# Gated linear attention of layer 0: the second 128 queries meet the first 128 keys through a decayed state

**Profile.** The page is one execution under the profiler, slowest core; times in us unless marked ns, Lnnn a source line. Parts: engine busy times, 40 slices in busy tenths (PEclk is TensorE's granted clock), DMA queues, the critical chain, the costliest instruction groups (busy, mean ns, idle before and its releaser), DMA issues.

```text
span 698.4 us, 14965 instructions
## 1 busy us (share of the span) xinstructions
PE 646.4 (93%) x4747; PEld 549.3 (79%) x4747; DVE 476.9 (68%) x1391; ACT 358.4 (51%) x883; POOL 262.6 (38%) x401
## 2 busy tenths in 40 slices
PE   5789999999999999999999999998999998899990
PEld 4767777777777777788788888887888887599980
DVE  5545555656565656578877877789998886267764
ACT  3766565665656565654323233226676762265550
POOL 4223324242424242423200000035757776356560
PEclk9999999999999999999999999999999999999995
DMA  9145535352534252322000000000322401222225
GB/s 318 36 181 129 149 73 135 71 133 63 134 75 130 73 132 70 94 51 91 19 20 23 23 23 23 23 5 1 99 89 84 140 17 36 57 67 70 73 55 188
DMA packets 46254, 57.09 MB, mean 82 GB/s; under 512 B 3688, under 2 KB 39944, under 8 KB 44024
## 3 DMA queue, kind: packets, MB, share of 16 engines
q1 hardware_dynamic: 43928, 51.73, 26.7%
q0 software_dynamic: 2272, 4.69, 2.0%
HBM read 37.79 MB, written 15.47 MB: 76 GB/s over the span
## 4 chain that ended last, share of the span: by engine, by line
PE 66%; DVE 15%; ACT 8%; issue 5%; DMA 2%; POOL 1%; ACTq 0%; DVEq 0%; SPq 0%; POOLq 0%
PE bank L1849 65%; ACT DB L1026 3%; DVE QM L1612 1%; ACT Q L997 1%; DVE QE L1613 1%; DVE XH L1588 1%; POOL expert_rows L851 1%; ACT SQ L1039 1%; DVE PB L1363 1%; DMA OT<-wmod 1%; PE bank L2014 1%; DVE XH L1266 1%; PE bank L2324 1%; DVE TMP L1388 1%; DVE ACC L1520 1%
## 5 line engine op out<-in xcount | busy, mean ns | idle before, releaser
L1363 DVE TENSOR_TENSOR PB<-bank,DB 128x512 f32<-128x512 f32 x96 | 61.8, 685 | 75.4 <-PE bank L1849 71.8
L1849 PE MATMUL bank<-HTB,WAH 128*128 128x256 f32 x512 | 103.3, 297 | 5.3 <-ACT Q L997 3.9
L1849 PEld LDWEIGHTS bank<-HTB,WAH 128*128 128x128 f32 x512 | 79.4, 190 | 22.3 <-issue 7.6
L1096 ACT ACTIVATE SIL<-bank 128x512 f32<-128x512 f32 x68 | 40.7, 598 | 104.7 <-PE bank L1849 104.7
L1026 ACT ACTIVATE DB<-NR,NC 128x256 f32<-128x256 f32 (+1 forms) x256 | 93.4, 446 | 0.2 <-DVE PB L1363 0.2
L1849 PE MATMUL bank<-HT,FWH 128*128 128x512 f32 x272 | 90.9, 415 | 0.0
L1520 DVE SCALAR_TENSOR_TENSOR ACC<-bank,COMB,ACC 128x128 f32<-128x128 f32 x256 | 72.0, 343 | 11.2 <-PE bank L1849 7.3
L1849 PEld LDWEIGHTS bank<-FW,HB 128*128 128x128 f32 x544 | 70.8, 191 | 8.5 <-DVE HB L1532 2.6
L1849 PE MATMUL bank<-FW,HB 128*128 128x128 f32 x544 | 72.0, 275 | 1.9 <-DVE HB L1532 1.9
L1849 PE MATMUL bank<-HTB,WAL 128*128 128x256 f32 x256 | 72.3, 283 | 0.0
L718 POOL TENSOR_TENSOR FWL<-FW,FWH 128x256 fp32r<-128x256 f32 x17 | 12.4, 734 | 138.0 <-ACT FWH L991 138.0
(11 more groups left out here) (257 smaller groups left out, 1394.1 us busy)
## 6 DMA issues: line engine op xcount, KB each, us to landing
NR<-decay_scratch SPq DMA_DIRECT2D x16, 1024.0 KB, 6.1
expert_rows<-FILL SPq DMA_DIRECT2D x16, 585.0 KB, 8.9
WALL<-w_ffn SPq DMA_DIRECT2D x8, 514.0 KB, 4.4
HTB<-HT SPq DMA_DIRECT2D x12, 256.0 KB, 2.5
XB<-expert_rows SPq DMA_DIRECT2D x39, 65.0 KB, 1.9
FW<-w_ffn SPq DMA_DIRECT2D x17, 128.0 KB, 2.1
YK<-result_rows SPq DMA_DIRECT2D x4, 512.0 KB, 5.2
FW<-w_ffn SPq DMA_DIRECT2D x17, 64.0 KB, 1.9
```

The lines of the kernel that those rows point to most:

```text
L1096: nc.scalar.activation(SIL[:, k, :], bank[k][:, :], ACT.Silu).then_inc(emptied[k], 1)
L1363: nc.vector.tensor_tensor(PB[:, par, e, :], bank[first + e][:, :], DB[:, par, e, :], ALU.mult).then_inc(emptied[first + e], 1)
L1849: return nc.tensor.matmul(out_, lhsT, rhs, start=start, stop=stop, **kw)
```

**Timings so far.**

| what | before |
|---|---|
| median of three runs | 700.33 us |
| the profiled execution, its time | 700.11 us |
| its span | 698.4 us |
| TensorE matmuls busy | 646.4 us (93%) |
| VectorE, ScalarE, GpSimd busy | 476.9, 358.4, 262.6 us |
| TensorE busy from 200 to 280 us | 78.59 of 80 us |
| in the same stretch VectorE, ScalarE, GpSimd | 47.77, 49.68, 27.58 us |

**Computes.**

```python
def step(s, inp):                     # over the 256 tokens of a batch
    qi, ki, vi, gi = inp
    s = jnp.exp(gi)[:, :, None, None] * s + ki[..., :, None] * vi[..., None, :]
    o = jnp.einsum('bhk,bhkv->bhv', qi, s)
    return (s, o)
...
log_decay = -jax.nn.softplus(x @ Wd.T + bd)
gate = jax.nn.sigmoid((x @ Wg.T).reshape(b, s, H, DH))
k_gated = k * gate
out = _gla_scan(q, k_gated, v, log_decay)
out = out * jax.lax.rsqrt(jnp.mean(out * out, -1, keepdims=True) + eps) * norm_w
out = out * jax.nn.sigmoid(x @ Wog.T)
return out @ Wo.T
```

**Modification.** The first 128 keys now meet only the first 128 queries as scores, for all eight heads in one step, so a half has two steps of scores, decays, mask, weighing and outputs, each of eight 128x128 tiles. The sums N start anew at token 128. What the first 128 tokens give the second 128 goes through a state per head. TensorE transposes the keys (bank 0), VectorE multiplies them by the decay to token 127 (KW), TensorE forms keys times values for pairs of heads (bank 1), ScalarE copies the two diagonal 64x64 blocks into BD, whose other blocks stay zero, GpSimd multiplies the second 128 queries by their decay from token 127 (QG, loaded broadcast through a scratch in memory, as NR is), and TensorE adds BD times these queries to banks 4 and 5. The last half loses its second pair of score banks and four filler matmuls.

```diff
@@ TensorE, the sums N
-                for c in range(t + 1):
-                    a = mm(bank[b_][:, P * t:P * t + P], Z[:, c, :, :]..., TRI[:, P * (t - c):P * (t - c) + P], c == 0, c == t)
+                mm(bank[b_][:, P * t:P * t + P], Z[:, t, :, :]..., TRI[:, 0:P], True, True)
...
+            mm(bank[b_][:, 0:P], TRL, Z[:, 0, :, :].rearrange("p b h -> p (b h)"), True, True).then_inc(filled[b_], 1)
@@ TensorE
-            def scores(m, kind, hh, first=2, at=None):
...
-                            a = mm(bank[first + e][:, S * n:S * n + S], KG[r, hh, j, 0:P], Q[r, hh, j, :], True, True)
...
-                            a = mm(bank[first + e][:, P * n:P * n + P], KG[r, hh, n, P:S], Q[r, hh, n, P:S], True, True)
+            def scores(n, p, hh):
+                for e in range(2):
+                    pe.wait_ge(emptied[2 + e], 2 * n + (base1[2 + e] + p))
+                for x_ in range(4):
+                    for e in range(2):
+                        r = slice(DH * e, DH * e + DH)
+                        a = mm(bank[2 + e][:, P * x_:P * x_ + P], KG[r, hh, x_, P * p:P * p + P], Q[r, hh, x_, P * p:P * p + P],
+                               True, True)
...
+            def turn_keys(n, hh):
+                pe.wait_ge(emptied[0], n + base1[0])
+                for j in range(4):
+                    a = nc.tensor.transpose(bank[0][:, P * j:P * j + P], KG[:, hh, j, 0:P], IDN[:, :])
+                a.then_inc(filled[0], 1)
+            def states(n, hh):
+                pe.wait_ge(emptied[0], n + (base1[0] + 1))
+                pe.wait_ge(emptied[1], n + base1[1])
+                for j in range(4):
+                    a = mm(bank[1][:, P * j:P * j + P], pair_of(KW, j), V[:, hh, 0, P * j:P * j + P], True, True)
+                a.then_inc(filled[1], 1)
+            def carried_outputs(n, hh):
+                pe.wait_ge(emptied[1], n + (base1[1] + 1))
+                pe.wait_ge(s_qc, n + 1)
+                for j in range(4):
+                    c = S * (j % 2) + P
+                    mm(bank[4 + j // 2][:, c:c + P], pair_of(BD, j), Q[:, hh, j, P:S], False, True, skip_group_check=True)
@@ TensorE, a half
                 for p in range(3):
-                    scores(3 * n + p, p, hh)
+                    if p < 2:
+                        scores(n, p, hh)
+                    if p == 0:
+                        turn_keys(n, hh)
+                    if p == 1:
+                        states(n, hh)
...                 (square sums, output projection, projections, as before)
-                    outputs(n, 3 * n + p, p, hh, (hh + p) % 2)
+                    if p == 1:
+                        carried_outputs(n, hh)
+                    if p < 2:
+                        outputs(n, p, hh)
@@ ScalarE, a half
+                decays(2 * n + 1, 1, hh, b, 0, 2 * at_least + 1)
                 for p in range(3):
-                    if p < 2:
-                        decays(3 * n + (p + 1), p + 1, ...)
-                    elif at_least < 15:
-                        decays(3 * n + 3, 0, 1 - hh, ...)
+                    if p == 1 and at_least < 15:
+                        decays(2 * n + 2, 0, 1 - hh, b + hh, 16 * (b + hh) + 16, 2 * at_least + 2)
+                    if p == 1:
+                        carried_state(n)
@@ ScalarE
+            def carried_state(n):
+                act.wait_ge(filled[1], n + (base1[1] + 1))
+                c = bank[1][:, :].rearrange("p (v j n) -> p v j n", v=2, n=P)
+                s = BD.rearrange("p v (j n) -> p v j n", n=P)
+                nc.scalar.activation(s[0:DH, :, :, 0:DH], c[0:DH, :, :, 0:DH], ACT.Copy)
+                nc.scalar.activation(s[DH:P, :, :, DH:P], c[DH:P, :, :, DH:P], ACT.Copy).then_inc(emptied[1], 1)
@@ GpSimd, at the end of its half
+            def carry_queries(n, hh, loads):
+                pool.wait_ge(s_cr[hh], loads)
+                pool.wait_ge(filled[3], 2 * n + (base1[3] + 2))
+                nc.gpsimd.tensor_tensor(Q[:, hh, :, P:S], Q[:, hh, :, P:S], QG[:, hh, :, :], ALU.mult).then_inc(s_qc, 1)
@@ VectorE, after the first weighing of a half
+            def weigh_keys(n, hh, b):
+                dve.wait_ge(filled[0], n + (base1[0] + 1))
+                dve.wait_ge(filled[1], n + base1[1])
+                nc.vector.tensor_tensor(
+                    KW.rearrange("p v t (h d) -> p v (t h) d", d=DH),
+                    bank[0][:, :].rearrange("p (v h d) -> p v h d", v=2, d=DH),
+                    KD[:, bass.ds(b, 1), HALF * hh:HALF * hh + HALF]... .to_broadcast([P, 2, HALF // 2, DH]), ALU.mult).then_inc(emptied[0], 1)
@@ SyncE
+            def load_carries(b, hh):
+                for k in range(2):
+                    sp.dma_start(QG[DH * k:DH * k + DH, hh, :, :], carry_scratch....partition_broadcast(DH)).then_inc(s_cr[hh], 16)
...
                     load_nr(b + 1, hh)
+                    sp.wait_ge(s_qc, n + 1)
+                    load_carries(b + 1, hh)
@@ TensorE, the last half
-            scores(46, 1, 1, 0, base1[0])
-            keep_busy(U, rt, 4, TRI[:, :])
...
+            states(15, 1)
             route(15, U, 0, 0, misc_of("gate_w"), E0)
-            outputs(15, 47, 2, 1, 1, 2, base1[2] + 46)
+            carried_outputs(15, 1)
+            outputs(15, 1, 1)
```

**Outcome.** The kernel now needs 4.3% more time.

The changed kernel took 730.97 us (729.88 to 732.34, four runs) against 700.65 us before: ratio 1.043, 95% interval 1.041 to 1.046. It is slower, as forecast, but by 30 us where 11 were forecast, and outside the range.

The account below looks back on a forecast made before the run. The prediction took TensorE as the limit, busy 78.59 of 80 us. It added 3 us of TensorE work, 8 us of stall, 1 us at the start and an even tail, and forecast 711 us, range 701 to 723.

Parts of the forecast that it names:

- ScalarE's extra stall: Start of each half: eight decay tiles, 2.44 us for 1.70, ahead of the Q eviction; about 0.5 us per half, 8 us.
- the tail: End of the kernel: loses four filler matmuls but gains a serial chain; about even.
- the earlier squares: ScalarE's squares no longer wait for a last output step; in the faster case (about 697 us, chance 0.13) they absorb longer decays.
- TensorE's work: Each half: 2.2 us of steps go, 2.4 us of transposes, state and carried matmuls come; about 0.2 us, 3 us in all.
- may be late for the carried matmuls in even halves: Even halves: GpSimd's multiplication of the queries may come late for TensorE's carried matmuls; no size given.
- the start: Before the loop: gains a small round trip through memory, about 1 us.

**Why the prediction was wrong.**

The direction was right, and so was the reason named for it, ScalarE at the start of a half. The size was wrong by a factor of almost three: 30 us measured (730.97 us), 11 forecast (711 us, range 701 to 723). The prediction's own terms, 3 + 8 + 1 us and nothing for the tail, add to 12 us and so to 712 us. Two steps failed most: ScalarE's extra stall, put at 8 us, measured 14.8 us, and the tail, put at about even, measured 8.8 us.

**The main cause.** The change took away the last output step of each half, 1.02 us of TensorE work that had covered ScalarE's evictions, and put 2.44 us of decays in place of 1.70 us at the head of the next half. At the head of an odd half ScalarE's unbroken run, from the last eviction of the half before (the tile TO) to the eviction of the queries (Q), grew from 3.8 us (before, 232.24 to 236.05 us) to 4.4 us. TensorE's work meanwhile, from the last projection to the projection that waits for Q, shrank from 3.6 us (outputs 1.02, scores 1.07, two projections 1.53, from start to start) to 3.0 us (scores 1.09, transposes 0.42, the same projections). By this sum that is 1.1 us more stall in such a half. Measured over the loop, TensorE's waits for ScalarE's evictions rose from 4.6 to 19.4 us: 14.8 us, 1.0 us per half, the largest part of the 30.4 us between the two profiled spans.

Runs bear it out. When TensorE's wait for the projections' banks was moved from the head of a half to behind its first scores and transposes, and nothing else, the kernel took 730.22 us: the 10.0 us of waits at the head went, and the waits for Q grew from 9.4 to 20.4 us. When ScalarE's 1.08 us of squares alone were moved from the end of a half into its third step, where ScalarE is idle, it took 723.9 us; with both changes 719.16 us, with 7.7 us of waits for Q left. The second theory, that the wait at the head of the half cost its 10 us by itself, fell with the first of these runs. How the loss divides between the lost cover (0.6 us) and the longer run of ScalarE (0.6 us) is read from the timeline; no run gave back one of the two alone.

**Step: ScalarE's extra stall, "about 0.5 us per half, 8 us in all".** The mechanism was right, the term was mis-sized: 1.0 us per half, 14.8 us. The lost output step counts nearly in full against the 0.42 us of transposes. And the earlier squares gave little back: in the odd half above they ran right behind the TO eviction before the change too (232.24 to 232.84 us, squares from 232.89), and over the whole loop they had waited for a last output step in six halves, 2.7 us in all.

The Trainium skill, page "VectorE: DVE Perf Modes", section "The TRN2 errata — SBUF-src ops pay a fixed extra latency per instruction", says that ScalarE pays a fixed cost per instruction on operands that lie in SBUF, so many small tiles pay it often; its formula gives, as an estimate, 0.29 us for 128 columns and 0.40 us for 256. The trace agrees: from the start of the first decay to the start of the eviction behind them, eight of 128 columns take 2.34 us (0.29 each), four of 256 take 1.60 us (0.40 each).

**Step: TensorE's work, "0.2 us per half, 3 us in all".** Right in kind, a little low. From start to start, before: three score steps 1.06, 1.06, 1.09 and three output steps 1.01, 1.01, 1.02, 6.25 us; after: 2 x 1.09, 2 x 1.03, 0.42, 0.92 and 0.98, 6.56 us: 0.31 us per half, 4.7 us over the loop's fifteen (busy 259.02 against 254.34 us). The prediction added durations, which overlap at their ends, and so overstated what went: 2.2 us where the starts show 2.0.

**Step: GpSimd "may be late for the carried matmuls in even halves".** It was named and given no price. It is late in seven halves by 0.45 us or so, 3.2 us.

**Step: the tail, "about even".** This failed. The last half took 21.37 us where it had taken 12.57 us, +8.8 us. TensorE takes its queue in order. The transposes of the normed batch, which wait for VectorE's XH, stand ahead of the last scores in both kernels; before, 4.86 us of work stood ahead of them and they did not wait, and after the change, without a second pair of score banks and the four fillers, TensorE stood 3.17 us. Later it stood 1.90 us for HT, which ScalarE makes behind its copies of the states. These waits are 5.1 us, and 1.0 us of work went. The rest, 4.8 us, is the clock: granted 0.69 in the 16.5 us behind the first wait. An execution with the same TensorE code and the same two waits in the last half, whose clock stayed at 1.00, had 16.60 us; three others had 19.74 to 20.69 us. With the transposes of the normed batch moved behind the states the last half was 15.80 us and the kernel took 727.04 us. With six filler matmuls in the gap the last half was 18.21 us and the clock fell behind the next wait instead, but the kernel's time did not change (730.97 us).

The Trainium skill, page "TensorE: Matmul & The Clock Gate", section "The mechanism", says that matmuls start and end in program order. The trace agrees: no score of the second step starts until the transposes ahead of it have waited their 3.17 us, 5.28 us after the half's first scores; with those transposes behind them the second scores started 2.69 us after.

**Step: the start, "about 1 us" later.** It came 1.9 us earlier: the first scores began at 40.57 us and not at 42.51 us. Why was not tried; in six further kernels with the same start they began between 39.86 and 41.53 us.

The account, from the two profiled executions: start -1.9; loop +22.2 (work 4.7, waits for ScalarE 14.8, for GpSimd 3.2, for VectorE -1.0, 0.5 not assigned); last half +8.8; rest +1.4; together, with rounding, the 30.4 us between the spans. The 1.4 us of the rest is within what executions differ by: in the six further kernels, whose code behind the loop is the same, that part took 382.7 to 385.2 us, against 382.7 before and 384.1 in the changed kernel. What stays open is how near to the kernel before the loop can come. With the wait at the head and the squares moved, an even half was 20.02 us (before 19.27) and an odd one 16.11 us (15.72). With the two blocks of decays moved to the second step as well, an even half was 19.78 us but an odd one 18.01 us, since the decays then stood ahead of the TO eviction, and the kernel took 728.67 us.

**What to carry to other kernels.**

When a change removes a step, ask what that step was hiding. List what the other engine must finish between the last work before it and the first work that waits, and compare the two sums. A wait for one engine at one place may come back as a wait for the same engine further on; move the first and see whether the time follows or only the name changes. When fillers or a second bank pair leave a tail, go through TensorE's queue in order and price each idle stretch twice, once for itself and once for the clock.

**What was not expected of the hardware.**

After the same idle stretch the granted clock of TensorE fell in some executions and not in others. In the first half, after 2.7 to 2.8 us of wait for ScalarE's eviction of the queries, the changed kernel's profiled execution kept 1.00 and took 18.49 us for that half; two later kernels with the same code there had 0.91 and took 19.97 and 20.00 us. In the last half, waits of 3.17 and 1.90 us brought instructions of up to twice their length (outputs 1.98 against 1.09 us) in four executions, whose clock was 0.75 to 0.83, and none in a fifth, 4.8 us shorter than the changed kernel's. In the kernel with the decays moved, the clock fell in mid-loop too (0.83 over 10.2 us), behind a half whose waits were under 2 us each. So in a kernel with such idle stretches a few microseconds come and go that a change elsewhere can seem to win or lose.
